# Adaptive layer-norm block: a residual and a second layer norm of two chains moved from VectorE to TensorE and ScalarE, in parts of 128 columns

### What is the reference?

```python
h = _layernorm(x) * (1 + ca) + sa
# attention: q, v = h @ W_up.T, h @ W_v.T; q = _pscan2(q, W, identity); (q * v) @ W_proj.T
x = x + ga * attention(h)
h = _layernorm(x) * (1 + cb) + sb          # the second layer norm
x = x + gb * experts(h)                     # top 2 of 8 experts by softmax(h @ gate_w)

def _combine(left, right, W):               # one scan level, left = right shifted by 1, 2, 4, ... tokens
    q, k = left, right                      # in 4 lanes of 32 channels
    v = (left + right) @ W
    att = softmax(q @ k.T / sqrt(32))       # 4 x 4 for each token
    z = rms_norm(att @ v) / (1, 2, 3, 4)
    return left + z
```

### What was edited?

It concerns chains 0 and 1, in slots 30 to 34. TensorE adds x to the projection in PSUM (an identity matmul ahead of the projection's own). ScalarE copies the sum out to x_sb in eight parts of 128 columns, each with its row sum (`accum_out`), takes the squares about the mean in eight more parts with their sums, and the root's first guess; VectorE refines the root in six small operations, with PSUM tiles among the operands; ScalarE writes the normalised rows in eight parts; GpSimd multiplies by the scale row and adds the shift row. VectorE's residual, centring, squares, sums and scalings for these two chains go away. In `choose` of the first pair the masks of equal logits are kept in PSUM. The helper `nth` only renumbers semaphore counts for the second pair.

```diff
+    def nth(k):
+        return k + 1 if k < B else k - 1
...
+        wide_sum, wide_sq, wide_var, wide_refined = (
+            ps_y[:, 0, 4 * small + 2 * k * J:4 * small + 2 * (k + 1) * J].rearrange("p (b j) -> p b j", b=2)
+            for k in range(4))
+        at = 4 * small + 8 * J
+        wide_is_top = ps_y[:, 0, at:at + 2 * SLOTS * E].rearrange("p (r i e) -> p r i e", r=2, i=SLOTS)
+        wide_top = ps_y[:, 0, at + 2 * SLOTS * E:at + 2 * SLOTS * E + SLOTS]
...
                 put(at + 1, "apply", "proj", b0)
-                put(at + 1, "residual", b0)
-                put(at + 1, "variance_own", b0)
+                put(at + 1, "spread", b0)
                 put(at + 1, "turn", "qv", b1)
+                put(at + 1, "normalise", b0)
+                put(at + 2, "modulate_wide", b0)
                 put(at + 2, "apply", "proj", b1)
-                put(at + 2, "inverse_root", b0)
-                put(at + 2, "modulate", b0)
-                put(at + 2, "shift", b0)
-                put(at + 2, "residual", b1)
-                put(at + 2, "variance_own", b1)
+                put(at + 2, "spread", b1)
+                put(at + 2, "normalise", b1)
+                put(at + 3, "modulate_wide", b1)
                 put(at + 3, "turn", "h2", b0)
-                put(at + 3, "inverse_root", b1)
-                put(at + 3, "modulate", b1)
-                put(at + 3, "shift", b1)
                 put(at + 4, "apply", "gate", b0)
                 put(at + 4, "turn", "h2", b1)
...
+            def modulate_wide(b):
+                pool.wait_ge(normal_parts[b], J)
+                tt(v_sb[:, b], v_sb[:, b], mod[:, b, CB:CB + 1, :].to_broadcast([P, J, C]),
+                   ALU.mult).then_inc(wide_scaled[b], 1)
+                pool.wait_ge(wide_scaled[b], 1)
+                tt(h2[:, b * J:(b + 1) * J, 0:C], v_sb[:, b], mod[:, b, SB:SB + 1, :].to_broadcast([P, J, C]),
+                   ALU.add).then_inc(h2_ready[b], 1)
...
                 if what == "proj":
-                    nc.scalar.activation(v_sb[:, b].rearrange("p j c -> p (j c)"), ps_t[:], ACT.Copy).then_inc(t_free, 2)
+                    for j in range(J):
+                        nc.scalar.activation(x_sb[:, b, j], ps_t[:, j * C:(j + 1) * C], ACT.Copy,
+                                             accum_out=stat[:, b, 0, j:j + 1]).then_inc(spread_parts[b], 1)
+                    act.wait_ge(spread_parts[b], J)
+                    nc.scalar.activation(stat[:, b, 3], stat[:, b, 0], ACT.Copy, scale=-1.0 / C).then_inc(t_free, 2)
...
+            def spread(b):
+                act.wait_ge(t_free, t_use["apply", "proj", b] + 2)
+                for j in range(J):
+                    nc.scalar.activation(q_sb[:, b, j], x_sb[:, b, j], ACT.Square, bias=stat[:, b, 3, j:j + 1],
+                                         accum_out=stat[:, b, 4, j:j + 1]).then_inc(spread_parts[b], 1)
+                act.wait_ge(spread_parts[b], 2 * J)
+                nc.scalar.activation(stat[:, b, 1], stat[:, b, 4], ACT.Copy, scale=1.0 / C,
+                                     bias=1e-5).then_inc(spread_parts[b], 1)
+                act.wait_ge(spread_parts[b], 2 * J + 1)
+                nc.scalar.activation(stat[:, b, 2], stat[:, b, 1], ACT.Ln).then_inc(spread_parts[b], 1)
+                act.wait_ge(spread_parts[b], 2 * J + 2)
+                nc.scalar.activation(stat[:, b, 5], stat[:, b, 2], ACT.Exp, scale=-0.5).then_inc(spread_parts[b], 1)
+                act.wait_ge(spread_parts[b], 2 * J + 3)
+                nc.scalar.activation(stat[:, b, 1], stat[:, b, 5], ACT.Square, scale=0.5 ** 0.5).then_inc(spread_parts[b], 1)
+            def normalise(b):
+                act.wait_ge(wide_root_ready[b], 2)
+                for j in range(J):
+                    nc.scalar.activation(v_sb[:, b, j], x_sb[:, b, j], ACT.Identity, scale=stat[:, b, 7, j:j + 1],
+                                         bias=stat[:, b, 6, j:j + 1]).then_inc(normal_parts[b], 1)
...
-            ahead = {"apply": apply_out, "inverse_root": does["inverse_root"], "second_exp": exponential}
+            ahead = {"apply": apply_out, "spread": spread, "second_exp": exponential}
...
                     if n + 1 < STAGES:
                         both_out(n + 1)
+                run_beside(n, {"normalise": normalise})
...
                 if what == "proj":
                     pe.wait_ge(w_out_ready, 1)
-                rhs, width = (w_out[:, b], C) if what == "proj" else (gate[:], E)
-                for j in range(J):
-                    last = nc.tensor.matmul(ps_t[:, j * width:(j + 1) * width], h_t[:, j * P:(j + 1) * P], rhs,
-                                            start=True, stop=True)
+                    pe.wait_ge(x_in[b], 16)
+                    for half in range(2):
+                        slots = range(half * J // 2, (half + 1) * J // 2)
+                        nc.tensor.matmul(ps_t[:, slots[0] * C:(slots[-1] + 1) * C], eye[:],
+                                         x_sb[:, b, slots[0]:slots[-1] + 1], start=True, stop=False)
+                        for j in slots:
+                            last = nc.tensor.matmul(ps_t[:, j * C:(j + 1) * C], h_t[:, j * P:(j + 1) * P], w_out[:, b],
+                                                    start=False, stop=j == slots[-1])
+                else:
+                    for j in range(J):
+                        last = nc.tensor.matmul(ps_t[:, j * E:(j + 1) * E], h_t[:, j * P:(j + 1) * P], gate[:],
+                                                start=True, stop=True)
                 last.then_inc(t_full, 2)
...
+            def spread(b):
+                dve.wait_ge(spread_parts[b], 2 * J + 4)
+                one = "p (j n) -> p j n"
+                k = step(nc.vector.tensor_reduce(wide_sq[:, b], stat[:, b, 4].rearrange(one, n=1), AX, ALU.add))
+                m = step(nc.vector.tensor_reduce(wide_sum[:, b], stat[:, b, 0].rearrange(one, n=1), AX, ALU.add))
+                after(k)
+                k = step(ts(wide_var[:, b], wide_sq[:, b], 1.0 / C, 1e-5, ALU.mult, ALU.add))
+                after(k)
+                k = step(stt(out=wide_refined[:, b], in0=stat[:, b, 1], scalar=-1.0, in1=wide_var[:, b], op0=ALU.mult,
+                             op1=ALU.mult))
+                after(k)
+                stt(out=stat[:, b, 7], in0=wide_refined[:, b], scalar=1.5, in1=stat[:, b, 5], op0=ALU.add,
+                    op1=ALU.mult).then_inc(wide_root_ready[b], 1)
+                dve.wait_ge(wide_root_ready[b], 1)
+                stt(out=stat[:, b, 6], in0=wide_sum[:, b], scalar=-1.0 / C, in1=stat[:, b, 7], op0=ALU.mult,
+                    op1=ALU.mult).then_inc(wide_root_ready[b], 1)
             def residual(b):
-                if b < 2:
-                    dve.wait_ge(t_free, t_use["apply", "proj", b] + 2)
-                else:
-                    dve.wait_ge(v_free, v_use["proj", b] + 1)
+                dve.wait_ge(v_free, v_use["proj", b] + 1)
                 k = step(tt(x_sb[:, b], x_sb[:, b], v_sb[:, b], ALU.add))
                 after(k)
...
-            def variance_own(b):
-                dve.wait_ge(centred_ready, B + b + 1)
-                st = stat[:, b]
-                n = step(tt(q_sb[:, b], v_sb[:, b], v_sb[:, b], ALU.mult))
-                after(n)
-                n = step(nc.vector.tensor_reduce(st[:, 4], q_sb[:, b], AX, ALU.add))
-                after(n)
-                ts(st[:, 1], st[:, 4], 1.0 / C, 1e-5, ALU.mult, ALU.add).then_inc(var_ready, 1)
...
+                equal, best = (wide_is_top, (wide_top, top[:, 1])) if pair == 0 else (is_top, (top[:, 0], top[:, 1]))
                 for r in range(2):
                     lg = logit[:, r]
-                    k = step(nc.vector.tensor_reduce(top[:, r], lg, AX, ALU.max))
+                    k = step(nc.vector.tensor_reduce(best[r], lg, AX, ALU.max))
                     after(k)
-                    k = step(tt(is_top[:, r], lg, top[:, r].rearrange("p (i e) -> p i e", e=1)
+                    k = step(tt(equal[:, r], lg, best[r].rearrange("p (i e) -> p i e", e=1)
                                 .to_broadcast([P, SLOTS, E]), ALU.is_equal))
                     if r == 1:
-                        tt(second[:, 0], top[:, 1], top[:, 0], ALU.subtract).then_inc(lead_ready, 1)
+                        tt(second[:, 0], best[1], best[0], ALU.subtract).then_inc(lead_ready, 1)
                     after(k)
-                    k = step(tt(is_top[:, r], is_top[:, r], early_first[:].rearrange("p (i e) -> p i e", i=1)
+                    k = step(tt(equal[:, r], equal[:, r], early_first[:].rearrange("p (i e) -> p i e", i=1)
                                 .to_broadcast([P, SLOTS, E]), ALU.mult))
                     after(k)
-                    k = step(nc.vector.tensor_reduce(first[:, r], is_top[:, r], AX, ALU.max))
+                    k = step(nc.vector.tensor_reduce(first[:, r], equal[:, r], AX, ALU.max))
                     after(k)
```

(22 more changed lines are left out.)

### Where does the old version spend its time?

One profiled execution on the slowest core, in us unless ns is written; L12 is line 12 of the kernel. 1 busy time (PEld: TensorE's weight loads), 2 busy tenths in 40 slices (PEclk: granted clock), 3 DMA queues, 4 the chain that ended last, 5 costly groups with the idle time before them and its releaser, 6 DMA issues. The chain is left out here.

```text
span 889.9 us, 12022 instructions
## 1 busy us (share of the span) xinstructions
PE 696.4 (78%) x3910; PEld 522.9 (59%) x3910; DVE 629.1 (71%) x875; ACT 269.2 (30%) x666; POOL 670.3 (75%) x500
## 2 busy tenths in 40 slices
PE   5769999888988888889875466756673699999981
PEld 3558766646646554555454344533332699989981
DVE  6657899999999999999999997897652740000033
ACT  3332322222222222222222122111111456656640
POOL 6897799998898898889886466468885617777761
PEclk9889999989999989999898787687886889999996
DMA  9910011110111011111101000011114237777774
GB/s 270 182 51 25 37 35 48 48 47 28 45 48 47 26 48 47 41 31 48 48 1 40 8 24 25 23 33 45 51 36 115 73 98 217 203 227 228 222 266 153
DMA packets 56515, 73.14 MB, mean 82 GB/s; under 512 B 7156, under 2 KB 32804, under 8 KB 56456
## 3 DMA queue, kind: packets, MB, share of 16 engines
q1 hardware_dynamic: 50728, 62.76, 25.7%
q0 software_dynamic: 4544, 9.38, 3.0%
q10 hardware_dynamic: 1184, 0.24, 0.1%
HBM read 34.72 MB, written 16.66 MB: 58 GB/s over the span
## 5 line engine op out<-in xcount | busy, mean ns | idle before, releaser
L1079 PE MATMUL ps_h<-terms,eye 128*128 128x512 f32 x480 | 255.7, 690 | 114.4 <-DVE terms L1471 114.4
L642 POOL TENSOR_TENSOR prod<-left,keys 128x768 f32<-128x768 f32 x160 | 288.3, 1827 | 18.3 <-DMA left<-ident_row 14.3
L1079 PEld LDWEIGHTS ps_h<-terms,eye 128*128 128x128 f32 x480 | 101.7, 222 | 241.6 <-issue 231.2
L651 POOL TENSOR_TENSOR q_sb<-left,z 128x512 f32<-128x512 f32 x78 | 97.2, 1268 | 79.3 <-DVE z L1447 79.2
L1411 DVE TENSOR_REDUCE score<-prod 128x48 f32<-128x1536 f32 x80 | 137.1, 1744 | 21.2 <-POOL prod L642 21.2
L1471 DVE TENSOR_TENSOR terms<-att,ps_v 128x1024 f32<-128x1024 f32 x120 | 138.9, 1212 | 0.4
L906 ACT ACTIVATE z_sq<-ps_h 128x512 f32<-128x512 f32 x80 | 47.8, 597 | 278.5 <-PE ps_h L1079 278.5
L703 POOL DMA_INDIRECT back_y<-prod,back_row x78 | 77.0, 988 | 41.6 <-ACT prod L989 23.1
L1617 DVE TENSOR_TENSOR v_sb<-v_sb,q_sb 128x1024 f32<-128x1024 f32 x4 | 4.9, 1222 | 136.6 <-DMA q_sb<-back_y 136.6
L1205 PE MATMUL ps_h<-rows_t,w_now 128*128 128x128 f32 x624 | 85.6, 282 | 4.4 <-DMA w_now<-in_L_ffn_w_dram 4.4
L1090 PEld LDWEIGHTS ps_v<-w_scan,both_t 128*128 128x128 f32 x640 | 78.4, 195 | 16.0 <-issue 14.1
(11 more groups left out here) (214 smaller groups left out, 928.7 us busy)
## 6 DMA issues: line engine op xcount, KB each, us to landing
w_now<-in_L_ffn_w_dram SPq DMA_DIRECT2D x78, 256.0 KB
left<-q_sb SPq DMA_DIRECT2D x36, 224.0 KB
prod<-sorted_h SPq DMA_DIRECT2D x18, 260.0 KB, 3.8
sorted_h<-terms SPq DMA_DIRECT2D x2, 1300.0 KB, 21.6
sorted_h<-terms SPq DMA_DIRECT2D x2, 1235.0 KB, 20.0
x_sb<-in_L_attn_x_dram SPq DMA_DIRECT2D x4, 512.0 KB, 6.7
v_sb<-back_y SPq DMA_DIRECT2D x4, 512.0 KB, 4.4
q_sb<-back_y SPq DMA_DIRECT2D x4, 512.0 KB, 5.3
```

The source lines that it names most:

```text
L642: tt(prod[:, n % 2, :, l], l4[:, :, l:l + 1, :].to_broadcast([P, J, KEYS, HD]), keys[:], ALU.mult).then_inc(pool_prod, 1)
L651: tt(q_sb[:, b, at], left[:, n % LEFTS, at], z[:, n % 2, at], ALU.add).then_inc(ready, 1)
L1079: last = nc.tensor.matmul(ps_h[:, half], eye[:], terms[:, half * J // 2:(half + 1) * J // 2, :, m], start=(m == 0), stop=(m == KEYS - 1))
```

### How long did it take before?

| | |
|---|---|
| time, median of 3 runs | 889.78 us (888.16 to 890.82) |
| the profiled execution's own time; its span | 891.69 us; 889.9 us |
| TensorE matmul busy | 696.4 us (78%) |
| VectorE busy | 629.1 us (71%) |
| GpSimd busy | 670.3 us (75%) |
| ScalarE busy | 269.2 us (30%) |

### What was expected?

VectorE was taken to set the pace in two scan slots. Gains of 9.7, 5.3, 1.5 and 3.2 us sum to 19.7 us: 889.8 - 19.7 = 870 us, within 864 to 880.

### What happened to the run time?

Change in run time: -2.5%.

The changed kernel takes 867.48 us (median of four, 866.17 to 871.06) against 890.3 us for the kernel before beside it: a ratio of 0.9754, 95% interval 0.9719 to 0.9788. A second series gave 869.59 us (865.31 to 872.63) against 889.87 us, 0.9758 (0.9709 to 0.9808). The forecast was 870 us within 864 to 880.

What follows compares the result with a forecast made beforehand.

Steps and rivals of the forecast that it cites:

- The first of the two slots that VectorE filled: Slot beginning at 478.45 us: 13.5 us of side work less 3.8 us of wait and short operations, 9.7 us gained.
- ScalarE's new work for one batch row: Sixteen parts 7.2 us, with small steps about 8.2 us, against a window of about 6 us; VectorE waits some 2.1.
- VectorE's six short operations: In the first slot, after VectorE's wait for ScalarE: estimated at 1.7 us, 3.8 us with that wait.
- the price of a part with its sum: ScalarE's chain: each part costs 0.258 + 0.192 = 0.45 us, sixteen parts 7.2 us.
- The price of a slot without side work: Slot after the two VectorE-paced ones: 15.63 us, so side work costs 13.5 and 6.4 us in those two.
- The second slot: Slot beginning at 507.60 us: 6.4 us of side work less 1.1 us for GpSimd's passes, 5.3 us gained.
- GpSimd's two passes: In the second slot: two passes over a chain stand before the next state, charged 1.1 us.
- The slot before these two: It also loses its residual and variance, but ScalarE's parts and GpSimd's products hold it: 1.5 us gained.
- The slot with the choice of the experts: Masks in PSUM: operations of 1.78 us fall near 0.29 us, about 3.2 us gained over three.
- The way to a slower kernel that was feared: ScalarE's short instructions precede the scan's squares and root: 11 us or more per chain exposed, twice; near 894 us; no chance given.

### Why was the prediction right?

**The main cause of the measured outcome** is that VectorE set the pace of the scan in the slots where the first pair's residual and norm stood, and the change took 33.7 us of work off it (170.72 to 137.02 us busy from slot 30 to the end of the scan). The kernel went from 890.3 to 867.48 us. From the scaling of z in slot 30 to that in slot 35 it became 18.5 us shorter in one profile and 20.4 in a second, and the rest of the scan stayed within 0.1 us. Filling VectorE again in one slot with 14.98 us of sums that nobody reads gave 9.33 us of that slot back and put the time at 878.29 us, with the other engines' work as in the changed kernel.

**Why it had to leave VectorE.** A part of that work was long only beside GpSimd's products: operations on 128 x 8 numbers took 1.73 us. With VectorE keeping the work and their small tiles put in PSUM they took 0.17 us each, and yet the kernel gained only 4.1 us (ratio 0.9954). In the slot where five whole-chain passes with two SBUF operands stand behind them, two of these grew from 1.23 to 2.71 and from 1.22 to 2.82 us and GpSimd's products from 7.08 to 10.03, and the slot gained 0.7 us; in the next slot, with two such passes, it gained 3.3. The Trainium skill's page "SBUF — State Buffer", section "SBUF: two separate sides", says that VectorE and GpSimd share a pair of ports as an exclusive lock, which a VectorE operation with two SBUF inputs takes against a GpSimd operation that reads SBUF. The rows here agree: such operations stretch and so do GpSimd's, while the sums with one input kept their 1.22 us and the operations with one operand in PSUM their 0.17.

**The first of the two slots that VectorE filled, forecast 9.7 us: 8.89 and 10.13 measured in two profiles, by other terms.** It was said that ScalarE's new work for one batch row takes 8.2 us and ends 2.1 us after VectorE's mix, and that VectorE's six short operations take 1.7 us. (8.2 us less the 5.7 us from ScalarE's exponential at 514.8 us to the end of the mix at 520.5 would be 2.5.) The work took 6.6 us (482.72 to 489.35), the wait was 0.80 us and the operations about 1.0 us (489.38 to 490.37). The step that was wrong is the price of a part with its sum, 0.258 + 0.192 = 0.45 us: the reading of the sum overlaps its own copy and the next part, and the parts came every 0.25 us from PSUM and every 0.39 us with a bias from SBUF. The forecast also left out a cost that went the other way: the eight normalising parts, 3.18 us, stood ahead of the scan's root, and VectorE waited 3.21 us for it in one profile and 2.11 us in the other. With those parts moved one slot later that wait was gone, and the interval between the scalings fell from 19.02 to 16.81 us in two profiles in which TensorE's matmuls of that slot took the same 7.08 us. The 1.24 us between the two gains, 8.89 and 10.13, are TensorE's too: the same twelve matmuls took 8.32 us at a granted clock of 0.64 and 7.08 us at 0.76.

**The price of a slot without side work was mis-sized.** The forecast took 15.63 us, from first sum to first sum, and so 13.5 and 6.4 us of side work. From scaling to scaling the same slot takes 17.60 us before and 17.68 after. Against that the two slots of 29.15 and 21.99 us held 11.6 and 4.4 us. Even 17.60 us is no lower bound, since a slot with side work took 16.77 us once the normalising parts were moved. The second slot was forecast to gain 5.3 and gained 3.81. Without side work, too, VectorE waits in a slot: before the change 2.64 us for GpSimd's products and 0.71 and 1.07 us for ScalarE in the slot behind these, and in the second slot after the change 3.54, 0.44 and 1.02 us.

**Smaller terms.** GpSimd's two passes were charged 1.1 us; the state behind them began at 520.60 us, 0.2 after the scaling ended, so they delayed it hardly at all. With ScalarE's normalising parts moved one slot later the scaling came earlier, and the state did wait 1.3 us for the passes, in both slots (from 497.58 to 498.91 and from 515.64 to 516.98). The slot before these two gained 2.47 us for a forecast of 1.5. The slot with the choice of the experts gained 3.44 us for 3.2, but not as forecast. With its masks back in SBUF the interval was 24.27 us, as in the kernel before (24.28), so the masks' place gave 3.4 us. Of these 2.1 are VectorE's: the first three operations on the masks fell by 3.1 us (0.76, 1.78 and 1.54 to 0.29, 0.30 and 0.38) and one behind them by 0.6, while two later ones grew by 1.6 (0.29 each to 1.45 and 0.69). The other 1.3 us are a shorter wait behind TensorE, which ran 14 matmuls there in 2.15 us at a granted clock of 0.84 instead of 3.47 us at 0.50.

**Sum.** The forecast of 19.7 us stands against 18.5 and 20.5 us in the scan of two profiles (207.47 before, 188.95 and 186.94 after). The mechanism was right; that the sum came so close is in part luck. The slots held less than was assumed, the parts cost less than was assumed, and a wait was left out. The way to a slower kernel that was feared, ScalarE's short instructions in front of the scan's root, was real, but it cost 2 to 3 us once and not 11 us twice.

**What stays open.** The gains of 2.47 us in the slot before the two and of 3.81 us in the second of them have no run of their own that takes them back. The part behind the scan took 213.05 us in one profile of the changed kernel and 218.38 in another (219.05 before), at granted clocks of 0.91, 0.88 and 0.89. So the first series of runs, at 867.48 us, holds some microseconds that the scan does not explain. They go with a wait for one load of weights (2.93 and 4.48 us) and with the granted clock behind it (1.00 and 0.81); what makes that wait long, and whether the clock follows from it, was not tried.

### What carries over to other kernels?

Before pricing side work by its busy time, find the length of the slot without it, measured between starts of an operation that passes a state on, not between starts of one that may wait; only the excess can be gained, and the rest turns into waits. When an engine is relieved, look at what the engine that takes the work has next in its program order, since parts that nothing waits for yet can stand ahead of the step on the path. Shortening operations that another engine stretches is worth less than their rows say while others of the same kind follow. Before an edit is given the credit for a difference of a microsecond or two, take a second profile of the same program and compare the granted clock: here two profiles of one program differed by 1.2 us in one slot and by 5.3 us behind the scan.

### What had not been expected of the hardware

Sums taken by ScalarE while it copies cost less than their two rows added up. In the kernel before, the one copy with a sum starts at 5.64 us and the reading of its sum at 5.80, inside the copy's 0.26 us, so that both together take 0.35 us and not 0.45. In a chain of eight out of PSUM a part of 128 columns came every 0.25 us (467.08, 467.34, 467.59 us), because the reading of the sum (0.19 to 0.25 us in the rows) overlaps the next copy as well. With a bias and an SBUF source it was every 0.39 us. And the stretch between VectorE and GpSimd was mutual: four products took 7.08 us beside stretched small operations, and 10.03 us beside three passes over a whole chain. A longer idle time of TensorE was followed by a slower start in two places: 14 matmuls took 2.15 us at a granted clock of 0.84 after 2.69 us idle and 3.47 us at 0.50 after 4.79 us, and eight took 1.16 us after 2.93 us idle and 2.07 after 4.48. Idle time alone does not settle it, since twelve others took 7.08 and 8.32 us after 3.48 and 3.44 us idle.
